# A selective-scan kernel: ScalarE's other work between decay and placement, y copied by ScalarE, last placement in two halves, and a head issued by two engines

## The edit

- ScalarE's slot was: decay, placement, side work. It is now: decay, copy of y, side work, placement (in the first slot of a chunk: decay, copy of y, placement, side work).
- The copy of y out of PSUM (128x128, once a chunk) goes from VectorE to ScalarE. TensorE's transpose of y now waits for the z before it by a wait of its own.
- The eighth placement of a chunk is made as two instructions of half the channels each. The first half signals as before; for the second, the scans from the fifth on wait, and so does the next chunk's first input term on TensorE.
- Slots of side work are moved, and the eight input terms of chunk 0 all go to slot 15 of step -1.
- In the head, ScalarE issues the loads of `per_row`, `out_proj` and `bout`, the first write of dx and the first load of dx. What is left to the SyncE queue is put in another order, the load of `a_rows` behind the first load of `delta_rows`. `out_proj` and `bout` are waited for only where they are used.
- The stores of dx and out, and the loads of delta within a step, change their order on the SyncE queue.

```diff
-    WEIGHT_LOADS = 4
+    WEIGHT_LOADS = 2
+    LOAD_FIRST_DX = 4
...
-    FIRST_STATS_X, STATS_X, NORM_X, TURN_X, SCALE_X = 0, (5, 6, 7), 2, 7, 8
-    REST_U = 1
-    PROJECT, B_REST, B_MIDDLE, B_LAST, SUM_DT, TAKE_T = 13, 13, 15, 15, 15, 15
+    FIRST_STATS_X, STATS_X, NORM_X, TURN_X, SCALE_X = 0, (5,6,7), 4, 7, 9
+    REST_U = 3
+    TAKE_PROJECT, DX_CAST = 13, 10
+    PROJECT, B_REST, B_MIDDLE, B_LAST, SUM_DT, TAKE_T = 12, 13, 14, 15, 14, 15
...
-    FIRST_INPUTS = (4, 4, 5, 6, 8, 9, 11, 12)
-
-    Y_TURN, PLACE_C = 2, 4
-    MIX, ADD_X = (13, 14), (13, 14, 15)
+    FIRST_INPUTS = (15,15,15,15,15,15,15,15)
+
+    Y_TURN, PLACE_C = 3, 5
+    MIX, ADD_X = (13,13), (13,14,15)
...
-    TURN_X1, COPY_X1, SUM_S, HIDDEN = 4, 4, 5, (5, 6, 7, 8)
-    SUM_G, BIAS_G, SUM_F, ADD_X1 = (9, 10), 10, 12, 11
+    TURN_X1, COPY_X1, SUM_S, HIDDEN = 2, 4, 5, (6,7,9,10)
+    SUM_G, BIAS_G, SUM_F, ADD_X1 = (10,11), 12, 12, 12
...
                 next_x(Step(-3))
                 write_a()
                 write_b(Step(-2))
-                load_a()
                 next_x(Step(-2))
                 load_b(Step(-1), 0)
-                write_dx(Step(-2))
                 write_delta(Step(-2))
+                write_b(Step(-1))
+                sp.wait_ge(*Step(-1).of(delta_written, 1))
                 sp.wait_ge(rows_zeroed.handle, 2)
-                load_dx(Step(-1), 0)
-                sp.wait_ge(*Step(-1).of(delta_written, 1))
                 load_delta(Step(0), 0, 0)
-                write_b(Step(-1))
+                load_a()
                 load_b(Step(-1), 1)
-                load_dx(Step(-1), 1)
+                load_dx(sp, Step(-1), 1)
                 load_delta(Step(0), 0, 1)
...
             def turn_y(st, k):
 
                 pe.wait_ge(*st.of(y_copied, 0, k - 1))
+                pe.wait_ge(*st.of(z_made, -1, k))
...
             def place_input(st, k, s, filled):
...
-                act.activation(state[:, (k + 1) % 2, :, 1 + 2 * G * s:1 + 2 * G * (s + 1)],
-                               filled[:, :].rearrange("p (t d) -> p d t", t=2 * G),
-                               ACT.Copy)\
-                   .then_inc(first_placed[0].handle if first_chunk(st, k) else input_placed.handle, 1)
+                placed = first_placed[0] if first_chunk(st, k) else input_placed
+                parts = 2 if s == UNITS - 1 else 1
+                for part in range(parts):
+                    ch = slice(part * (P // parts), (part + 1) * (P // parts))
+                    act.activation(state[:, (k + 1) % 2, ch, 1 + 2 * G * s:1 + 2 * G * (s + 1)],
+                                   filled[:, :].rearrange("p (t d) -> p d t", t=2 * G)[:, ch, :],
+                                   ACT.Copy).then_inc((rest_placed if part else placed).handle, 1)
...
+                        slot = UNITS * k + s
+                        for c in range(2):
+                            if slot == y_slot(st, c, 0) and is_chunk(2 * r + c - 2):
+                                copy_y(st, c)
+                        if s > 0:
+                            others(st, k, s)
                         before, kb, sb = slot_before(st, k, s)
                         if is_chunk(2 * before.r + kb + 1) and not first_chunk(before, kb):
                             place_input(before, kb, sb, input_ps)
-                        slot = UNITS * k + s
...
+                        if s == 0:
+                            others(st, k, s)
...
             def prepare(st, slot):
 
+                if first_of_all(st) and slot == PROJECT - 1:
+                    write_dx(act, st)
+                if st.r == -1 and slot == LOAD_FIRST_DX:
+                    act.wait_ge(rows_zeroed.handle, 1)
+                    load_dx(act, st, 0)
```

More of the change, by code:

```diff
@@ L194, in build @@
          setup_dve, setup_act, setup_done, a_split, a_written, a_loaded, ffn_setup, ffn_biased, diag_made,
-         ffn_ready) = (
+         ffn_ready, late_weights) = (
             sig(name, 0) for name in (
@@ L198, in build @@
                 "c_zeroed", "setup_dve", "setup_act", "setup_done", "a_split", "a_written", "a_loaded", "ffn_setup",
-                "ffn_biased", "diag_made", "ffn_ready"))
+                "ffn_biased", "diag_made", "ffn_ready", "late_weights"))
         exponent_filled = sig("exponent_filled", 16)
@@ L205, in build @@
         input_placed = sig("input_placed", 16)
+        rest_placed = sig("rest_placed", 2)
         first_placed = [sig(f"first_placed{p}", 0) for p in range(2)]
@@ L409, in both_blocks, with load_dx, write_dx @@
             return b_parts[:, a, :, :].rearrange("p h (b c) -> p (h b) c", c=NS)[:, 0:2 * H2:3, :]
+        def load_dx(queue, st, k):
+            if not is_chunk(2 * st.r + 2 + k):
+                return
+            queue.wait_ge(*st.of(dx_written, 1))
+            queue.wait_ge(*st.of(input_filled, 0, 8 * k + 8))
+            for g in range(G):
+                lo = (2 * g + k) * QT * P
+                queue.dma_start(dx_rows[32 * g:32 * g + TERMS, k, g, :, :].rearrange("p q c -> p (q c)"),
+                             all_parts_thrice(dx_dram[st.r + 1, :, lo:lo + QT * P])
+                             ).then_inc(rows_loaded[k].handle, 16)
+        def write_dx(queue, st):
+            queue.wait_ge(*st.of(dx_last, 2))
+            for g in range(G):
+                queue.dma_start(token_group(dx_dram[st.r + 2], g),
+                             dx_parts[g:P:G, :, :, :].rearrange("p h a c -> p (h a) c")
+                             ).then_inc(dx_written.handle, 16)
         Step.setup = setup_done
@@ L417, in _ @@
             sp.dma_start(x_in[:, :], x[0:P, :]).then_inc(x_loaded.handle, 16)
[L418 to L422, removed]
+            sp.dma_start(x_proj_sb[:, :], x_proj).then_inc(weights_loaded.handle, 16)
+            sp.dma_start(wdt_sb[:, :], dt_proj).then_inc(weights_loaded.handle, 16)
             def write_a():
@@ L461, in load_b @@
                                  ).then_inc(rows_loaded[k].handle, 16)
[L463 to L473, removed]
             def write_b(st):
@@ L489, in write_delta @@
                     ).then_inc(delta_written.handle, 16)
[L491 to L496, removed]
             def load_x(tile):
@@ L510, in first_steps @@
                 write_b(Step(-2))
-                load_a()
                 next_x(Step(-2))
                 load_b(Step(-1), 0)
-                write_dx(Step(-2))
                 write_delta(Step(-2))
+                write_b(Step(-1))
+                sp.wait_ge(*Step(-1).of(delta_written, 1))
                 sp.wait_ge(rows_zeroed.handle, 2)
-                load_dx(Step(-1), 0)
-                sp.wait_ge(*Step(-1).of(delta_written, 1))
                 load_delta(Step(0), 0, 0)
-                write_b(Step(-1))
+                load_a()
                 load_b(Step(-1), 1)
-                load_dx(Step(-1), 1)
+                load_dx(sp, Step(-1), 1)
                 load_delta(Step(0), 0, 1)
                 next_x(Step(-1))
-                write_dx(Step(-1))
+                write_dx(sp, Step(-1))
                 write_delta(Step(-1))
@@ L534, in step @@
                 load_b(st, 0)
-                load_dx(st, 0)
+                load_dx(sp, st, 0)
                 load_delta(st, 1, 1)
@@ L541, in step @@
                 load_b(st, 1)
-                load_dx(st, 1)
+                load_dx(sp, st, 1)
+                sp.wait_ge(*st.of(delta_written, 1))
+                load_delta(Step(r + 1), 0, 0)
                 if is_tile(r - 2):
@@ L546, in step @@
                     sp.dma_start(out[(r - 2) * P:(r - 1) * P, :], y_out[:, :]).then_inc(out_stored.handle, 16)
-                sp.wait_ge(*st.of(delta_written, 1))
-                load_delta(Step(r + 1), 0, 0)
                 if is_tile(r + 2):
-                    write_dx(st)
+                    write_dx(sp, st)
                     write_delta(st)
+                load_delta(Step(r + 1), 0, 1)
                 if is_tile(r + LEAD):
                     write_b(Step(r + 1))
-                load_delta(Step(r + 1), 0, 1)
             first_steps()
@@ L566, in _ @@
             pe.wait_ge(setup_done.handle, 1)
-            pe.wait_ge(weights_loaded.handle, 16 * WEIGHT_LOADS)
             def exponent(st, k, s):
@@ L572, in exponent @@
                 if last_chunk(st, k) and s == 1:
-                    pe.wait_ge(*st.of(input_placed, 0, UNITS))
+                    pe.wait_ge(*st.of(rest_placed, 0, 1))
                 if st.r == 0 and k == 0 and s == 0:
@@ L594, in scan_input @@
                     pe.wait_ge(*st.of(input_placed, 0, 8 * k + s))
+                    if s == 0:
+                        pe.wait_ge(*st.of(rest_placed, 0, k))
                 if s == 0:
@@ L646, in step @@
                     pe.wait_ge(a_loaded.handle, 16 * G)
+                if r == 1:
+                    pe.wait_ge(late_weights.handle, 16 * WEIGHT_LOADS)
                 if r == LAG:
@@ L684, in prepare @@
```

(65 more changed lines are left out.)

## The program it belongs to

```python
def step(h, inp):                       # once per token, state h is 256 channels x 64
    dt, bt, xt, ct = inp
    dA = jnp.exp(dt[..., None] * A)
    h = dA * h + (dt * xt)[..., None] * bt[:, None, :]
    y = jnp.einsum('bdn,bn->bd', h, ct)
    return (h, y)

# attention part, x is (32, 512, 256)
xn    = (x - mu) / sqrt(var + EPS) * ln_w + ln_b
proj  = xn @ w_xproj                    # dtr | B | C, 64 columns each
delta = softplus(proj[..., :64] @ w_dt + b_dt)
_, ys = lax.scan(step, 0, (delta, B, xn, C))
x = x + (y + x_in * Dp) @ w_out         # on the layer-normed x
# feed-forward part
s = layernorm(x) @ Win + bin_
g = sum_h(relu(s[..., None] * W1 + b1) * W2) + b2
x = x + g @ Wout + bout
```

## Where the time went without the edit

| | before |
|---|---|
| time, median of 3 runs | 772.71 us (772.52 to 772.96) |
| the profiled execution's own time | 773.09 us |
| its span, slowest core | 771.3 us |
| DVE (VectorE) busy | 694.9 us, 90% |
| PE (TensorE) busy | 656.5 us, 85% |
| ACT (ScalarE) busy | 654.9 us, 85% |
| POOL (GpSimd) busy | 557.3 us, 72% |
| DVE busy between 280 and 325 us | 43.50 of 45.00 us |
| ACT busy between 280 and 325 us | 42.12 of 45.00 us |
| PE busy between 280 and 325 us | 41.32 of 45.00 us |

### Its profile

How to read it: one execution, slowest core, us unless ns; L and a number is a source line. 1 busy time by engine, 2 the same in 40 slices (tenths; PEclk the granted TensorE clock), 3 DMA queues, 4 the chain that set the end, 5 groups by cost and what they waited for, 6 DMA issues and landing times.

```text
span 771.3 us, 16970 instructions; the slowest of 8 cores (767.5 to 771.3 us)
## 1 busy us (share of the span) xinstructions
PE 656.5 (85%) x6560; PEld 345.9 (45%) x6560; DVE 694.9 (90%) x599; ACT 654.9 (85%) x990; POOL 557.3 (72%) x306
## 2 busy tenths in 40 slices
PE   2255998899898989989899989989898989899895
PEld 2222544444454535445454544445454544444473
DVE  6449999999999999999899999999999998989981
ACT  3259798899989999899999999998999989798933
POOL 7619959797988979798788979798697959602100
PEclk9999999999999999999999999999999999999996
DMA  3332222222222221222222121222221122120000
GB/s 85 81 88 75 54 63 62 60 65 57 80 53 71 66 59 64 63 72 52 78 53 70 58 68 64 59 82 48 72 63 58 59 61 66 46 72 34 24 16 14
DMA packets 72146, 46.95 MB, mean 61 GB/s; under 512 B 56057, under 2 KB 62650, under 8 KB 71994
## 3 DMA queue, kind: packets, MB, share of 16 engines
q1 hardware_dynamic: 72066, 45.87, 21.6%
HBM read 34.11 MB, written 11.73 MB: 59 GB/s over the span
## 4 chain that ended last, share of the span: by engine, by line
PE 34%; ACT 21%; DVE 15%; issue 14%; SPq 6%; DMA 6%; POOL 3%; ACTq 0%; DVEq 0%
PE y_ps L638 13%; DVE state L965 13%; ACT decay L780 8%; PE input_ps L599 7%; PE exponent_ps L580 7%; ACT hidden L895 5%; DMA delta_rows<-delta_parts 3%; SPq L447 3%; ACT state L767 2%; SPq L479 2%; PE post_ps L719 1%; ACT c_cols L831 1%; ACT xn_t L854 1%; PE post_ps L743 1%; DMA dx_parts<-dx_parts_sb 1%
## 5 line engine op out<-in xcount | busy, mean ns | idle before, releaser
L965 DVE TENSOR_TENSOR_SCAN state<-decay,state 128x1040 f32<-128x1040 f32 x256 | 611.8, 2412 | 21.3 <-ACT decay L780 13.0
L767 ACT ACTIVATE state<-input_ps 128x1024 f32<-128x1024 f32 x248 | 276.8, 1116 | 48.1 <-PE input_ps L599 44.6
L638 PE MATMUL y_ps<-state,c_cols 128*32 128x128 f32 x3968 | 280.8, 411 | 18.5 <-DVE y_tok L981 10.2
L780 ACT ACTIVATE decay<-exponent_ps 128x1024 f32<-128x1024 f32 x252 | 262.1, 1040 | 6.8 <-PE exponent_ps L580 6.1
L580 PE MATMUL exponent_ps<-delta_rows,a_rows 128*128 128x256 bf16 x1008 | 154.1, 276 | 45.7 <-ACT decay L780 35.0
L638 PEld LDWEIGHTS y_ps<-state,c_cols 128*32 128x32 f32 x3968 | 124.8, 119 | 103.1 <-issue 71.9
L599 PE MATMUL input_ps<-dx_rows,b_rows 128*128 128x512 bf16 x504 | 155.4, 391 | 1.9 <-ACT state L767 1.9
L1123 POOL COPY state<-state 128x64 f32<-128x64 f32 x56 | 96.0, 1714 | 75.1 <-DVE state L965 75.1
L580 PEld LDWEIGHTS exponent_ps<-delta_rows,a_rows 128*128 128x128 bf16 x1008 | 88.4, 98 | 116.7 <-ACT decay L780 87.2
L599 PEld LDWEIGHTS input_ps<-dx_rows,b_rows 128*128 128x128 bf16 x504 | 29.2, 98 | 111.2 <-issue 83.9
L341 POOL TENSOR_SCALAR x_ln<-x,moments,rstd 128x256 f32<-128x256 f32 x14 | 69.7, 4975 | 1.5
(11 more groups left out here) (128 smaller groups left out, 567.2 us busy)
## 6 DMA issues: line engine op xcount, KB each, us to landing
b_rows<-b_parts SPq DMA_DIRECT2D x128, 72.0 KB
dx_rows<-dx_parts SPq DMA_DIRECT2D x128, 72.0 KB
delta_rows<-delta_parts SPq DMA_DIRECT2D x256, 36.0 KB
b_parts<-b_parts_sb SPq DMA_DIRECT2D x64, 48.0 KB, 1.9
dx_parts<-dx_parts_sb SPq DMA_DIRECT2D x64, 48.0 KB, 2.0
delta_parts<-delta_parts_sb SPq DMA_DIRECT2D x32, 96.0 KB, 2.2
x_in<-in_x SPq DMA_DIRECT2D x16, 128.0 KB, 2.2
x_res<-in_x SPq DMA_DIRECT2D x16, 128.0 KB, 2.2
```

The lines of the kernel that those rows point to most:

```text
L638: last = mm(y_ps[32 * g:32 * g + 32, 0:P], c_cols[:, kp, t, :], state[:, kp, :, 1 + G * (2 * s + n) + g], start=(s == 0 and n == 0), stop= ...
L767: act.activation(state[:, (k + 1) % 2, :, 1 + 2 * G * s:1 + 2 * G * (s + 1)], filled[:, :].rearrange("p (t d) -> p d t", t=2 * G), ACT.Copy)\
L780: act.activation(decay[:, s % 4, :, 1:W], exponent_of(st, k, s)[:, :].rearrange("p (d t) -> p d t", t=TC), ACT.Exp).then_inc(decay_made.ha ...
L965: dve.tensor_tensor_scan(stretch, decay[:, s % 4, :, :].rearrange("p d t -> p (d t)"), stretch, 0.0, ALU.mult, ALU.add).then_inc(scanned.h ...
```

## Expected

The prediction took VectorE to bound the chunks, with ScalarE next. From 772.7 us it took off 8 us in the chunks and 6 us in the head, giving 758.7 us, range 752 to 767.

## Measured

The edit cost 5.0% of the run time.

The change made the kernel slower: 810.91 us median of 4 runs (808.12 to 814.30), against 772.62 us (772.01 to 772.96) before; the ratio is 1.0499, 95% interval 1.0454 to 1.0543. 758.7 us was predicted, with a range of 752 to 767.

The account below looks back on a forecast made before the run.

Parts of the forecast that it names:

- side work now runs in just that wait: ScalarE in the chunks: 19 us of added work fits in about 49 us of waiting, where side work now runs.
- VectorE-bound chunks, 8 us from the copy: Chunks, bound by VectorE: 7 of the copy's 8.8 us come off, and 1 of 13.0 us waiting for decays.
- ScalarE's price, 11 us for copies and 8 us for halves: ScalarE in the chunks: 31 copies of y add about 11 us, halved placements 8 us, 19 us in all.
- Head, 6 us: Before the first scan: dx lands some 6 us earlier; first scan at about 49 us instead of 55.5.
- Tail, no change: The kernel's tail: no change in time.
- The way to slower: ScalarE's full slots delay placements, TensorE's input terms and exponents; VectorE waits for decays, ending at 777 us; slower: chance 0.09.
- The sum: Whole kernel: 772.7 less 8 in the chunks and 6 in the head gives 758.7 us.

## Review

### Why the prediction was wrong

The main cause of the measured 38 us of loss is where work stands, not how much there is. A step of the kernel has 16 slots, and every engine goes through them in order. The transpose of the feed-forward's normalised x was moved on TensorE from slot 4 to slot 2, where GpSimd hasn't ended its 4.9 us normalisation, and the normalisation of the next tile's x was moved on VectorE from slot 2 to slot 4, which holds up the load of the next x and the loads of B and dx behind it in SyncE's queue. With these two constants put back, and all the rest of the change kept, the kernel took 771.0 us instead of 810.9.

- **The slots were taken as free: the step that failed.** The prediction summed the durations of what moves between engines (the copy, the halved placement) and the head's loads, and gave the list of new slot constants no term at all. Its sentence that "side work now runs in just that wait" looked at ScalarE alone and left out whether the inputs of moved work on TensorE and in the load queue would be ready in the new slots. They weren't. TensorE stood 34.5 us in 14 stands before the transpose (0.0 before) and 23.7 us for dx_rows in the chunks, and VectorE's idle time for decays before scans rose from 13.0 to 48.3 us. The first could be read from the trace before the change: in one step GpSimd's normalisation ran from 316.8 to 321.8 us, while TensorE was through with slot 2 by 320.1 us, so a transpose put there would wait about 1.6 us. Moving only the transpose to slot 2 in the kernel before gave 14 stands of 23.2 us in all and a time 15.0 us longer.
- **The transpose.** Put back alone, it took the kernel from 810.9 to 788.2 us, 22.7 us. The stands were longer in the kernel after than in the kernel before with only the transpose moved, 34.5 us against 23.2, and GpSimd's small power operation ahead of the normalisation accounts for the difference. On the slowest core 5 of its 16 executions took 2.70 us instead of 0.58, each where a scan of VectorE began within 6 ns of its start, and exactly the 5 stands behind them lasted 3.87 us; the other 9 lasted 1.6 to 1.9 us. The cores differ in this count, and their spans go with it: 787.8 and 789.5 us on the two cores with no such long operation, 812.5 us on the one with five. That is how things go together on 8 cores; no run held the operation apart from the scan.
- **The loads of dx.** The normalisation of x put back alone took the waits for dx_rows from 23.7 to 3.3 us and the time from 810.9 to 803.2 us. On top of the transpose it is worth 17.2 us (788.2 to 771.0). The two are not additive, and the share of each depends on which is mended first.
- **VectorE-bound chunks, 8 us from the copy: the mechanism that was claimed did not act by itself.** With the transpose and the normalisation of x back in their slots, the chunks still took 4.9 us more than before. A third pair of slots did that: the last part of the feed-forward's hidden layer on ScalarE had moved from slot 8 to 10, and TensorE's first part of the sum over it, which by the program waits for the whole layer, only from 9 to 10, so TensorE stood 19.2 us there (5.4 us before). With the hidden layer's last two parts one slot earlier the kernel took 756.0 us, and the chunks 11.0 us less than before. While that wait was there, the copy on ScalarE was a loss: put back on VectorE it made the kernel 9.0 us faster (762.1 instead of 771.0 us). What the copy is worth once the hidden layer is in its place wasn't run. Even there the 11.0 us aren't the predicted sum: VectorE's busy time fell by 2.8 us only (694.9 to 692.1), as the copies' 8.8 us went and the scans took 5.7 us more (611.8 to 617.5), and most of the rest is idle time that is gone, 7.9 us of it before scans for decays (13.0 to 5.1), where the prediction had 1 us.
- **ScalarE's price, 11 us for copies and 8 us for halves.** The copies took 9.8 us. ScalarE's busy time rose by 7.4 us in all (654.9 to 662.3), not 19: placements in 279 instructions took 281.3 us, 248 took 276.8 before, so the halves cost 4.5 us.
- **Head, 6 us.** On the slowest core the first scan came 3.5 us earlier in the kernel after, and 6.1 to 8.8 us earlier in the four kernels that had the normalisation of x back in slot 2. So the size was about right once that slot doesn't take part of it. The path to it was only in part as told: with both slots back the load of dx was issued at 29.0 us instead of 34.9, 5.9 us earlier, but TensorE's first input term from it came at 38.6 us instead of 41.8, so dx came 3.2 us earlier and not 6. The head's edits weren't run apart.
- **Tail, no change.** 25.5 us before, 25.4 us after.
- **The way to slower.** It had the symptom right, VectorE waiting for decays because TensorE comes late with the exponents, and laid it to ScalarE, full in its slots, at 777 us. With all of ScalarE's new kinds of work in place and its slot order kept, and three slot constants mended, the kernel takes 756.0 us, so that wasn't it; with the late hidden layer, though, ScalarE's copy did cost time.
- **The sum.** 772.7 - 8 - 6 = 758.7 us lies near the 756.0 us of the kernel with its three slots mended. That is partly luck: the chunks gave 11.0 us instead of 8, and mostly by less waiting instead of less work.

### What to carry to other kernels

Where a piece of work stands in an in-order program is a term of the sum like any other: for each piece that moves, write down when its input is ready and when the in-order engine comes to it, by the timeline of before, and count the difference once a tile for every engine queued behind it. Look first where the producer is slow and on another engine (here GpSimd, 4.9 us, and in 5 of 16 tiles 2.1 us more before it) and where a queue of loads waits for something that its later loads don't need. Here, taking work off the busiest engine cost time while the engine that feeds it stood elsewhere; so mend the waits of the engine that feeds it first, and then judge the move.

### What the runs showed of the hardware

- **A slower clock behind some waits.** Around one 3.87 us wait of TensorE the granted clock was 1.00 before it, 0.64 behind it and then 1.00 again; behind the 1.26 us wait before the g sum it was 0.51, close to the lower of the two levels, 1.2 GHz. The windows view, first of after (columns: stretch, its length, busy us of PE, PEld, DVE, ACT and POOL with their counts, granted clock, DMA share, GB/s):

```profile
330.00:334.00 4.00, 3.67 (x42) 1.71 (x42) 3.88 (x6) 4.00 (x9) 3.33 (x3) 1.00 0.27 61
334.00:338.60 4.60, 0.75 (x6) 0.11 (x2) 3.61 (x2) 1.96 (x3) 4.56 (x1) 0.90 0.01 1
338.60:342.00 3.40, 3.38 (x28) 2.06 (x29) 0.74 (x1) 1.51 (x3) 0.00 (x0) 0.64 0.05 4
342.00:346.00 4.00, 4.00 (x45) 1.82 (x43) 4.00 (x3) 3.99 (x5) 1.95 (x1) 1.00 0.12 36
```

then of the kernel with the transpose and the normalisation of x back in their slots:

```profile
338.50:340.00 1.50, 0.24 (x3) 0.15 (x4) 1.50 (x2) 1.50 (x5) 1.50 (x1) 1.00 0.16 66
340.00:343.50 3.50, 3.50 (x30) 1.84 (x29) 3.16 (x3) 1.81 (x2) 3.50 (x4) 0.51 0.14 53
343.50:347.00 3.50, 3.50 (x38) 2.12 (x37) 2.98 (x2) 2.78 (x4) 3.42 (x3) 1.00 0.14 42
```

The four exponent matmuls took 1.06 us behind the first wait, against 0.60 us elsewhere, and over the whole span TensorE was busy 670.1 us after against 656.5 us before, for the same 6,560 matmuls: 13.6 us. In the kernel after, on its slowest core, the clock fell behind all five stands of 3.87 us before the transpose and behind one of the nine shorter ones. In the kernel before with only the transpose moved it fell behind two of the 14 stands of up to 1.7 us, and TensorE was busy 657.8 us, 1.3 us more. The Trainium skill, TensorE: Matmul & The Clock Gate, Part 1, says that the array's clock is halved when the engine has been idle and comes back when it has been busy. The trace agrees in the direction, 1.00 to 0.64 behind the 3.87 us wait and 1.00 again behind the matmuls after it; behind most of the shorter waits the granted clock stayed at 1.00.

- **GpSimd beside a scan: a few nanoseconds decide.** The power operation on one element per partition took 0.58 us where it began 0.25 us before VectorE's next scan, and 2.70 us where the scan began at the same time (330.85 us), though the two share no operand. The 8 cores of all eight profiled kernels hold 1,024 of these operations. 84 took about 2.7 us, and at every one of them a scan began between 12 ns before and 5 ns after it. 812 had a scan begin 5 ns or more behind their own start, and 128 had none beside them; none of these took longer than 0.59 us. The Trainium skill, GPSIMD Engine Reference, 8. Key points, says that GpSimd shares its SBUF interfaces with VectorE and contends with VectorE instructions that have two SBUF inputs; the scan reads decay and state from SBUF, and the trace agrees, with 2.1 us lost in each of the 84.

- **Less even cores.** The spans of the 8 cores lay between 787.8 and 812.5 us after, 25 us apart, and between 767.5 and 771.3 us before; with both slots back they lay 3.9 us apart again. In the kernel after the spans rise with the number of long power operations on the core: 787.8 and 789.5 us with none, 791.4 with one, 800.3 with two, 800.4 and 802.5 with three, 800.7 with four, 812.5 with five. With both slots back there were up to five on a core as well, but TensorE came to the transpose late enough, and the spans didn't follow. That these operations spread the cores isn't shown by an experiment of its own.
